# Transposes between the rounds of products, whole look-ups between the layers, weights split later, and the last reads on three queues

## The edit

The list of steps is laid out anew: transposes of the half's second tile stand between the product rounds of the first, those of the next half's first tile between the rounds of the second, a look-up is issued with both parts in one piece, one before each step of layers 1 and 2, and three stand at the end of the half. The upper parts of the weights are made ahead of taking the second half's first look-up instead of ahead of the first products, the lower parts behind the masks of the look-up after it; the small vectors get a semaphore of their own, and the ids of the second half's first look-up are loaded before the weights. The last read of the pairs is shared by the queues of SP, GpSimd and ScalarE. The count after which SP starts to read pairs goes from 4 steps to 5 and now also counts rounds of products. (`looks_of(h)` lists the look-ups of half h, `tile_batches(t)` returns the same five batches for every tile.)

```diff
-LOOKS = HALVES * NL
+FIRST = NL
+LOOKS = [(0, f) for f in LF[:FIRST]] + [(h, f) for h in range(1, HALVES) for f in LF]
 IDS = 3
 LATE_TABLES = NL // 4 * 4
 
+UPPER_AT = {(n, 0): [n + 2] for n in range(NL - 2)}
+LOWER_AT = {(n, 0): [n + 1] for n in range(NL - 1)}
...
-LAST_SP, LAST_POOL = BANDS[0::2], BANDS[1::2]
-GET_AFTER, GET_STEP = 4, 3
+LAST_SP, LAST_POOL, LAST_ACT = BANDS[0::3], BANDS[1::3], BANDS[2::3]
+GET_AFTER, GET_STEP = 5, 3
...
 def first_steps():
 
-    turns = iter([("T", 0, b) for b in range(NB)])
-    for n in range(2 * NL):
-        yield ("L", *divmod(n, 2))
-        if n >= 7 and n % 2 == 1:
-            step = next(turns, None)
-            if step:
-                yield step
-    yield from turns
+    for n in range(FIRST):
+        yield "L", n, 0
+        yield "L", n, 1
+        if n >= FIRST - len(BATCHES):
+            yield "T", 0, n - (FIRST - len(BATCHES))
 
 
 def half_steps(h):
 
 
     a, b = HALF * h, HALF * h + 1
-    looks = iter([("L", (h + 1) * NL + n // 2, n % 2) for n in range(2 * NL)] if h + 1 < HALVES else [])
+    last = h + 1 == HALVES
+    looks = iter(looks_of(h + 1))
+    turns = iter([("T", b, i) for i in range(len(tile_batches(b)))])
+    next_turns = iter([] if last else [("T", b + 1, i) for i in range(len(BATCHES))])
 
     def mlp(u):
         return [("E", h - 1, u)] if h > 0 else []
 
+    def one(rest):
+        return [s for s in [next(rest, None)] if s]
+
     def look():
-        return [s for s in [next(looks, None)] if s]
+        return [("L", v, e) for v in one(looks) for e in range(2)]
+    early = h > 0 and not last
     for r in range(ROUNDS):
         yield "G", a, r
+        if early:
+            yield from one(turns)
     if h > 0:
         for t in range(KZ):
             yield "S", h - 1, t
-    for u in range(L20):
+    for u in range(L30):
         yield from look()
         yield from mlp(u)
-    for i in range(NB):
-        yield "T", b, i
-        yield from look()
-        if L20 + i < L30:
-            yield from mlp(L20 + i)
+        if u >= L20 - 1 or not early and not last:
+            yield from one(turns)
+    yield from turns
     yield "S", h, KZ
     for r in range(ROUNDS):
         yield "G", b, r
-        yield from look()
-    if h + 1 < HALVES:
-        for i in range(NB):
-            yield from look()
-            yield "T", b + 1, i
+        yield from one(next_turns)
+    yield from look()
+    rest = look()
+    yield from rest[:1]
+    yield from next_turns
+    yield from rest[1:]
+    yield from look()
     yield from mlp(L30)
...
             load_dense(sp, 0)
             sp.dma_start(idx[:, 2:TILES, :], ids[2 * P:B, :].rearrange("(t p) f -> p t f", p=P)).then_inc(s_idx[2], 16)
+            next_ids(sp, FIRST)
             sp.wait_ge(s_table_lo, LATE_TABLES)
             sp.sem_inc(s_load_open, 1)
             sp.dma_start(w1z_in, w1z).then_inc(s_weights, 16)
             sp.dma_start(w1d_in, w1[PAIRS:PAIRS + D, :]).then_inc(s_weights, 16)
             sp.dma_start(w2_in, w2.rearrange("(c p) n -> p c n", p=P)).then_inc(s_weights, 16)
-            for v in range(NL, NL + IDS):
+            for v in range(FIRST + 1, FIRST + IDS):
...
             for kind, n, i in steps():
-                if kind in "LTE" and waiting is not None:
+                if kind in "LTEG" and waiting is not None:
...
                 if r == 0:
-                    pe.wait_ge(s_xt, (t + 1) * NB)
-                    pe.wait_ge(s_look_taken, (t // HALF + 1) * NL)
+                    pe.wait_ge(s_xt, batch_no(t + 1, 0))
+                    pe.wait_ge(s_look_taken, looks_of(t // HALF)[-1] + 1)
...
             def take_lookup(v):
 
-                f, h = LF[v % NL], v // NL
-                if v == NL:
+                h, f = LOOKS[v]
+                if v == FIRST:
                     act.wait_ge(s_w_lo, 3)
                 act.wait_ge(s_look, v + 1)
                 for k in range(HALF):
...
-                    act.wait_ge(s_pairs[1], h * (16 * len(BANDS)) + 16 * len(LAST_SP))
+                    act.wait_ge(s_pairs[1], h * (16 * len(BANDS)) + 16 * len(LAST_SP + LAST_ACT))
...
                 elif kind == "L":
-                    if i == 0 and 2 <= n + 2 < NL:
-                        upper_table(n + 2)
-                    elif i == 1:
+                    if i == 1:
+                        if n == FIRST:
+                            upper_weights()
                         take_lookup(n)
-                        if n == NL - 1:
-                            upper_weights()
+                    for j in UPPER_AT.get((n, i), []):
+                        upper_table(j)
                 elif kind == "G":
                     take_round(n, i)
                 elif kind == "S":
+                    if n == HALVES - 1 and i == 0:
+                        open_pairs(act, TILES - 1)
+                        lay_out_pairs(act, TILES - 1, LAST_ACT, s_pairs[1])
                     upper_part(n, i)
                 elif kind == "E":
                     end_step(n, i)
...
                 if kind == "L":
-                    if n + 1 < NL and i == 0:
-                        lower_table(n + 1)
-                    if n + 1 < LOOKS:
+                    lowered = LOWER_AT.get((n, i), [])
+                    if i == 0:
+                        for j in lowered:
+                            lower_table(j)
+                    if n + 1 < len(LOOKS):
                         mask(n + 1, i)
-                    if n == NL - 1 and i == 1:
+                    if i == 1:
+                        for j in lowered:
+                            lower_table(j)
+                    if n == FIRST and i == 1:
                         lower_weights()
                 elif kind == "S":
                     split_input(n, i)
...
-                act.wait_ge(s_weights, 16 * 6)
+                act.wait_ge(s_weights, 16 * 3)
```

More of the change, by code:

```diff
@@ L57, with tile_batches @@
 PARTS = max(PART.values())
-LOOKS = HALVES * NL
+FIRST = NL
+LOOKS = [(0, f) for f in LF[:FIRST]] + [(h, f) for h in range(1, HALVES) for f in LF]
 IDS = 3
 LATE_TABLES = NL // 4 * 4
+UPPER_AT = {(n, 0): [n + 2] for n in range(NL - 2)}
+LOWER_AT = {(n, 0): [n + 1] for n in range(NL - 1)}
 BATCHES = [(0, 3, 6), (12, 15, 18, 21), (16, 19, 22, 25), (11, 14, 17, 20), (4, 24)]
-NB = len(BATCHES)
 RING = 6
 DEEP = max(len(b) for b in BATCHES)
+def tile_batches(t):
+    return BATCHES
+ALL_BATCHES = [b for t in range(TILES) for b in tile_batches(t)]
 BANDS = list(range(NF, 0, -KZ))
-LAST_SP, LAST_POOL = BANDS[0::2], BANDS[1::2]
-GET_AFTER, GET_STEP = 4, 3
+LAST_SP, LAST_POOL, LAST_ACT = BANDS[0::3], BANDS[1::3], BANDS[2::3]
+GET_AFTER, GET_STEP = 5, 3
 ASIDE_SP, ASIDE_POOL = (0, 1), (2, 3)
@@ L94, with looks_of @@
 PLACE = places()
+def looks_of(h):
+    return [v for v, (at, f) in enumerate(LOOKS) if at == h]
 def first_steps():
-    turns = iter([("T", 0, b) for b in range(NB)])
-    for n in range(2 * NL):
-        yield ("L", *divmod(n, 2))
-        if n >= 7 and n % 2 == 1:
-            step = next(turns, None)
-            if step:
-                yield step
-    yield from turns
+    for n in range(FIRST):
[3 more added lines that the diff above has]
+            yield "T", 0, n - (FIRST - len(BATCHES))
 def half_steps(h):
     a, b = HALF * h, HALF * h + 1
-    looks = iter([("L", (h + 1) * NL + n // 2, n % 2) for n in range(2 * NL)] if h + 1 < HALVES else [])
+    last = h + 1 == HALVES
+    looks = iter(looks_of(h + 1))
+    turns = iter([("T", b, i) for i in range(len(tile_batches(b)))])
+    next_turns = iter([] if last else [("T", b + 1, i) for i in range(len(BATCHES))])
     def mlp(u):
         return [("E", h - 1, u)] if h > 0 else []
+    def one(rest):
+        return [s for s in [next(rest, None)] if s]
     def look():
-        return [s for s in [next(looks, None)] if s]
+        return [("L", v, e) for v in one(looks) for e in range(2)]
+    early = h > 0 and not last
     for r in range(ROUNDS):
         yield "G", a, r
+        if early:
+            yield from one(turns)
     if h > 0:
@@ L218, in build @@
         s_weights = sem("s_weights")
+        s_small = sem("s_small")
         s_w_hi = sem("s_w_hi")
@@ L248, in batch_no @@
         def batch_no(t, b):
-            return t * NB + b
+            return sum(len(tile_batches(k)) for k in range(t)) + b
         def rows_value(m):
-            return 16 * sum(len(BATCHES[i % NB]) for i in range(m % RING, m + 1, RING))
+            return 16 * sum(len(ALL_BATCHES[i]) for i in range(m % RING, m + 1, RING))
         def table_arrives(i):
@@ L351, in _ @@
                     load_ids(sp, i)
-                else:
+                elif i < FIRST:
                     next_ids(sp, i)
@@ L363, in _ @@
             sp.dma_start(w2_in, w2.rearrange("(c p) n -> p c n", p=P)).then_inc(s_weights, 16)
-            for v in range(NL, NL + IDS):
+            for v in range(FIRST + 1, FIRST + IDS):
                 next_ids(sp, v)
```

(28 more changed lines are left out.)

## The program it belongs to

```python
e = jnp.stack([tbl_f[ids[:, f]] for f in range(26)], axis=1)
combined = jnp.concatenate([e, r_dense_x[:, None, :]], axis=1)      # 2048 x 27 x 128
interact = jnp.einsum('bfd,bgd->bfg', combined, combined)
z = interact[:, TRIU_I, TRIU_J]                                     # 351 pairs, k=1
h = jnp.concatenate([z, r_dense_x], axis=1)                         # 2048 x 479
h = jnp.maximum(h @ W_top1 + b_top1, 0.0)                           # 512
h = jnp.maximum(h @ W_top2 + b_top2, 0.0)                           # 256
y = h @ W_top3
```

## The kernel as it stood

| | before |
|---|---|
| median of 3 runs | 436.19 us |
| the profiled execution's own time | 437.6 us |
| its span | 435.8 us |
| PE (matmul) busy | 378.8 us (87%) |
| DVE busy | 236.6 us (54%) |
| ACT busy | 191.8 us (44%) |
| POOL busy | 271.9 us (62%) |
| share of the chain that ended last | PE 74%, DMA 8%, ACT 5%, DVE 5% |

### Its profile

One profiled execution on the slowest core, in us unless ns is written; L12 is line 12 of the kernel. 1 busy time (PEld: TensorE's weight loads), 2 busy tenths in 40 slices (PEclk: granted clock), 3 DMA queues, 4 the chain that ended last, 5 costly groups with the idle time before them and its releaser, 6 DMA issues.

```text
span 435.8 us, 8704 instructions
## 1 busy us (share of the span) xinstructions
PE 378.8 (87%) x3184; PEld 360.7 (83%) x3184; DVE 236.6 (54%) x719; ACT 191.8 (44%) x437; POOL 271.9 (62%) x286
## 2 busy tenths in 40 slices
PE   0657778898999999999999999999999999988637
PEld 0656677898999899989999899989998999887536
DVE  3978837562756455673567366736666456511011
ACT  2333353245453555345443554355444554455313
POOL 6777704757577766777477757775677757770120
PEclk9988889899999999999999999999999999999959
DMA  7788703544344443344343334443334434331110
GB/s 169 197 214 193 231 10 91 108 97 96 94 94 110 101 115 85 92 112 111 76 110 101 98 91 107 104 105 99 85 92 120 111 74 108 91 85 30 33 19 0
DMA packets 36339, 44.21 MB, mean 101 GB/s; under 512 B 18351, under 2 KB 28913, under 8 KB 36298
## 3 DMA queue, kind: packets, MB, share of 16 engines
q1 hardware_dynamic: 27178, 25.55, 21.3%
q0 software_dynamic: 9120, 18.11, 19.8%
HBM read 38.08 MB, written 5.55 MB: 100 GB/s over the span
## 4 chain that ended last, share of the span: by engine, by line
PE 74%; DMA 8%; ACT 5%; DVE 5%; SPq 3%; issue 3%; POOL 1%; POOLq 0%; ACTq 0%; DVEq 0%
PE look_ps L456 30%; PE gram_ps L472 22%; PE shared_ps L480 6%; PE shared_ps L481 5%; PE shared_ps L482 5%; DMA gram<-in_tbl 5%; PE turn_ps L440 5%; DVE masks L675 4%; ACT xt L579 2%; SPq L326 2%; PE shared_ps L510 2%; DMA products<-gram 1%; DVE z_lo L662 1%; DMA pairs<-products 1%; ACT table_hi L545 1%
## 5 line engine op out<-in xcount | busy, mean ns | idle before, releaser
L422 POOL DMA_INDIRECT rows<-in_tbl,idx x272 | 266.4, 980 | 123.1 <-issue 80.8
L675 DVE TENSOR_SCALAR masks<-ids_b,row_no 125x256 fp32r<-125x256 int32 x640 | 195.8, 372 | 72.7 <-PE look_ps L456 59.8
L456 PE MATMUL look_ps<-masks,table_hi 125*128 125x256 f32 x640 | 173.1, 303 | 32.9 <-DVE masks L675 15.9
L456 PE MATMUL look_ps<-masks,table_lo 125*128 125x256 f32 x640 | 163.8, 289 | 0.0
L456 PEld LDWEIGHTS look_ps<-masks,table_hi 125*128 125x128 f32 x640 | 125.9, 197 | 40.3 <-issue 27.9
L456 PEld LDWEIGHTS look_ps<-masks,table_lo 125*128 125x128 f32 x640 | 126.3, 197 | 0.0
L472 PE MATMUL gram_ps<-xt 128*104 128x104 f32 x1024 | 103.2, 259 | 4.5 <-ACT gram L591 2.4
L472 PEld LDWEIGHTS gram_ps<-xt 128*104 128x104 f32 x1024 | 100.1, 175 | 8.4 <-ACT xt L569 5.0
L591 ACT COPY gram<-gram_ps 104x832 f32<-104x832 f32 x64 | 54.5, 852 | 72.5 <-PE gram_ps L472 71.9
L569 ACT COPY xt<-turn_ps 128x512 f32<-128x512 f32 (+2 forms) x80 | 42.1, 527 | 31.8 <-PE turn_ps L440 30.3
L480 PE MATMUL shared_ps<-z_hi,w_hi 128*128 128x256 f32 x128 | 38.1, 298 | 14.9 <-DVE z_lo L662 14.9
(11 more groups left out here) (35 smaller groups left out, 188.5 us busy)
## 6 DMA issues: line engine op xcount, KB each, us to landing
ids_b<-in_ids_t SPq DMA_DIRECT2D x72, 125.0 KB
products<-gram SPq DMA_DIRECT2D x62, 84.5 KB
rows<-in_tbl,idx POOLq DMA_INDIRECT x272
gram<-in_tbl SPq DMA_DIRECT2D x3, 448.0 KB
gram<-in_tbl SPq DMA_DIRECT2D x2, 560.0 KB
xt<-in_tbl SPq DMA_DIRECT2D x2, 560.0 KB
dense_x<-in_dense_t SPq DMA_DIRECT2D x8, 128.0 KB, 2.4
xt<-in_tbl SPq DMA_DIRECT2D x2, 448.0 KB
```

What stands on the lines that cost most here:

```text
L422: pool.indirect_dma_start(rows[:, m % RING, k, :], None, tables[f], bass.IndirectOffsetOnAxis(ap=idx[:, t, f:f + 1], axis=0),).then_inc(s_ ...
L456: last = nc.tensor.matmul(look_ps[:, 0:HS], (table_hi, table_lo)[part][:, table_at[f] + e * PART[f] + k, :], masks[:, e, k, :], start=firs ...
L675: last = nc.vector.tensor_scalar(masks[:, e, k, :], ids_b[:, v % IDS, :], row_no[:, row_kind[LOOKED[f]], at:at + 1], None, ALU.is_equal)
```

## On the chip

Run time went up by 3.0%.

The changed kernel takes 450.72 us (median of 4 runs, 447.61 to 451.98); the kernel before took 436.6 us beside it. The ratio is 1.0297 with a 95% interval of 1.0232 to 1.0362: slower by 3% (the two medians alone give 1.032). The profiled execution has a span of 449.4 us against 435.8.

What follows compares the result with a forecast made beforehand. TensorE was taken to set the time in the steady stretch, with only its small gaps to win. Sum: 436.2 - 1.5 (start) - 0.9 (end) + 0 (steady halves) = 433.8 us; predicted 434.0 us, range 429.0 to 439.5.

Steps and rivals of the forecast that it cites:

- The steady halves stay about even.: Steady halves: 2.2 us of stops per half before, against 1.5 us in the cluster plus 0.75 us after; net 0.
- One cluster of three look-ups at the end of the half, 1.5 us of stops; 0.75 us after the split pairs.: End of each half: masks (2.19 us for eight) cannot outrun TensorE (1.93 us), 1.5 us; late masks after pairs' split, 0.75.
- The weights' lower parts stop TensorE about 5 us, and 2 to 3 us come back in front of the first products, where less idling keeps the clock up.: Start: weights' rounding no longer holds first products 2 to 3 us; 3.50 us of lower parts stop TensorE about 5 us.
- the 5 us stall on late ids: Start: an existing 5 us stall (3.31 us of DMA plus the masks), partly hidden in the weights' stop.
- Net -1.5 us: Start of the kernel: weights' stop against earlier first products, partly hidden ids stall and higher clock; 1.5 us gained.
- The last reads get shorter by one issue, -0.9 us.: End of the kernel: last reads on three queues instead of two, at least one issue fewer per queue; 0.9 us gained.
- The strongest way to the other side: Whole kernel: each half loses 1 us more to late masks, weights' stop hides nothing; 441 us, chance of slower 0.23.

## Afterwards

### Why the prediction failed

I forecast 434.0 us, slightly faster; the kernel takes 450.7 us. **The main cause: the new order brings TensorE to the sixth look-up of each half before its ids have arrived, since the load of these ids is issued by SP behind nine reads of the pairs.** The number: with one more buffer of ids, which lets each load be issued one look-up earlier, the changed kernel takes 439.2 us against 437.7 for the kernel before beside it (ratio 1.001); and with the reads issued one to a step, so that they no longer stand in front of the ids in one block, 441.2 us against 437.2 (ratio 1.008).

- *"The steady halves stay about even."* This step failed: each of six took 1.5 us more. I had compared TensorE's stops for ScalarE's copies, for the split pairs and for VectorE's masks, and each engine's order of work, but not the SP queue, which walks the same list of steps. In the trace of the kernel before it is visible (SP's timeline, then TensorE at the sixth look-up):

```profile
201.83 3.20 SPq L305 DMA_DIRECT2D products<-gram  x4
205.15 0.40 SPq L278 DMA_DIRECT2D ids_b<-in_ids_t  x1
206.72 7.34 SPq L326 DMA_DIRECT2D pairs<-products  x9
214.18 2.74 SPq L278 DMA_DIRECT2D ids_b<-in_ids_t  x3
224.81 0.36 PE L456 MATMUL look_ps<-masks,table_hi 125*128 125x256 f32 x1
```

  SP begins to write a tile's products to DRAM at 201.83 us, and behind nine reads the ids of the fifth look-up go out at 214.18 and those of the sixth at 214.64, 12.8 us after 201.83; TensorE came to the sixth at 224.81, 23.0 us after. In the changed kernel the ids go out no sooner (13.1 us) and TensorE is there after 17.1 us (129.65 - 1.55 - 111.02), 5.9 us sooner. What the old order had to spare is an estimate from the 3.31 us that such a load took to land: the ids of the fifth look-up were there at about 217.5 and VectorE began their masks at 218.11, 0.6 us later; those of the sixth at about 217.9, and VectorE began their masks at 221.24, 3.3 us later. In another half of the same trace VectorE already stood 2.01 us for ids, ahead of the fifth look-up's masks at 124.92 us, and TensorE just did not stop for it.

  What I did count was about right: with a fourth buffer of ids the six halves take 280.4 us against 280.1.
- *"One cluster of three look-ups at the end of the half, 1.5 us of stops; 0.75 us after the split pairs."* Right in mechanism and size: with the fourth buffer 0.69 and 0.52 us idle in the cluster, 0.4 us after the pairs' split, and 0.23 us more for each of the three stops (see the last section), 2.3 us in all where I had 2.25.
- *"The weights' lower parts stop TensorE about 5 us, and 2 to 3 us come back in front of the first products, where less idling keeps the clock up."* Right in the trace: 5.55 us idle, the first tile's products are put aside 2.4 us earlier, and the granted clock is 1.00 of full speed from 60 to 65 us where it was 0.69. What I left out is that the clock then falls behind the stop of 5.55 us: to 0.69 from 70 to 75 us, where it was 1.00, with 16 products of a look-up 0.21 us apart instead of 0.12, about 1.5 us. And *"the 5 us stall on late ids"* that this stop was to hide was over-sized: of it TensorE stood idle 1.86 us, the rest it had work. *"Net -1.5 us"* was not measured: with the order of steps and SP's count put back, and the weights and the third queue as changed, the kernel takes 438.8 us against 437.7 (ratio 1.003, 0.999 to 1.007). With the changed order and the weights' split alone put back it is 454.1 us (ratio 1.040, against 1.030 for the changed kernel).
- The first half is a second thing that I did not forecast: it takes 48.6 us instead of 43.5 and stays there with the fourth buffer; the earlier start makes up for a part of it (2.4 us in the changed kernel, 4.0 with the fourth buffer). With the steps of before and the weights moved it took 46.0 us, with the new steps and the weights put back 46.8, and with neither, in the kernel before with the third queue, 41.7; so by these single traces both have a part. What in the new steps costs there stays open.
- *"The last reads get shorter by one issue, -0.9 us."* Wrong. From the last copy of products to the first upper part of the pairs it took 11.8 us before and 12.3 after; with the third queue as nearly the only change, 12.0. The issue was saved: the last one began 6.2 us after the put-aside, where it had been 7.3. But it took 4.98 us to land instead of 3.42 (4.66 with the third queue as nearly the only change). Why it lands later is not shown. The Trainium skill, "DMA: Bandwidth & Descriptors", section "Rules for kernel authors", says that spreading transfers over the issuing engines does not help bandwidth and only saves the sequencers' issue time; the trace agrees and shows that here even the saved issue time (3.90 us of issues on SP before, 2.26 after) did not shorten the wait.
- The 1.6 us between the last two tiles are in the clock: the last 64 products took 7.72 us where they took 6.11, with a mean granted clock of 0.68 of full speed from 413 to 417 us, so part of it at 1.2 GHz, behind the same three short waits for transposes. Nothing shows it to be a cost of the change: with a fourth buffer of ids and with the reads one by one this stretch took 20.8 us, as before, and in the kernel before with nothing but the third queue 22.3 us.
- The strongest way to the other side that I named, late masks in the cluster and the weights, gave 441 us; it had the right engine waiting, at the wrong look-up and for the wrong reason, and my range ended 11 us below the result.

### What to carry to other kernels

When the order of steps is laid out anew, follow every queue that walks the list, also those that only issue transfers, and ask of each load how long before its use it lands; a margin of 0.6 us at one look-up and of 3.3 at the next is none when the compute moves ahead by 5.9. Look for it also where nothing seems to stop: an engine off the critical path that already waits for its loads, as VectorE did for 2.0 us here, says that they are late. Where small loads that are needed soon share a queue with a block of slow issues, break the block up or add a buffer: here the first gave back most of 3%, the second all that could be measured. To put the loads ahead of the block was not tried. A waiting engine named in the table of waits is the end of the chain, not its cause.

### What the runs showed of the hardware that I had not expected

- An issue of a strided read of the pairs kept the SP queue 0.63 to 1.15 us from 90 to 400 us of the changed kernel (median 0.75), a load of ids 0.26 to 0.40 us; nine of the former took 6.9 to 7.3 us, and the ids behind them went out only then. With the reads issued one by one some loads of ids held the queue 1.0 to 2.4 us. ScalarE's queue took 1.65 us for its first such issue and 3.2 to 3.5 us for three, SP 2.26 us for three.
- A stop of TensorE costs more than its idle time, by 0.23 us: the ten look-up products behind it took 1.43 us from the start of the first to the end of the last, where ten in a stream add 1.20 to the end of what ran before. The Trainium skill, "TensorE: Matmul & The Clock Gate", section "Step-by-step: what each phase is for", says that the drain of one product overlaps the filling by the next only in a stream; the trace agrees: behind the stop of 1.55 us the start of a product follows the start of the one before the stop by 1.83 us, its own start to the next one's is 0.19 us, and in a stream both are 0.12 us.
- The same sequence of transposes and short waits (0.77, 0.77 and 0.46 us) left the granted clock at 1.00 in the kernel before and let it fall to a mean of 0.68 over 4 us in the changed one, 7.72 us instead of 6.11 for 64 products; in the kernel before with the third queue alone the 64 products took 7.60 us. So a difference of this size between two single traces says nothing about the change.
- The start of the kernel differs from trace to trace by more than the gain that I looked for there: in five kernels with the same first steps and weights the first products were put aside at 58.8 to 62.4 us.
